# A running maximum in place of per-set partial sums in a cross-attention stage

**Trace summary.** How to read it: one execution, slowest core, us unless ns; L and a number is a source line. 1 busy time by engine, 2 the same in 40 slices (tenths; PEclk the granted TensorE clock), 3 DMA queues, 4 the chain that set the end, 5 groups by cost and what they waited for, 6 DMA issues and landing times. The chain is left out here.

```text
span 737.9 us, 12360 instructions
## 1 busy us (share of the span) xinstructions
PE 612.5 (83%) x4078; PEld 535.0 (73%) x4078; DVE 468.6 (63%) x1101; ACT 388.4 (53%) x752; POOL 358.5 (49%) x280
## 2 busy tenths in 40 slices
PE   3799988988998856749899999996697699899970
PEld 1598967876897756738678888875694598799960
DVE  5746485577558436752489999998458588433333
ACT  3466644654663513222489999987314406166620
POOL 2677655674775323322244455533175274235545
PEclk9899999999999985969999999999898999999995
DMA  8253432241537870002111111201334012436435
GB/s 295 71 214 120 202 135 114 114 155 72 223 118 179 100 109 21 1 8 85 58 37 37 36 36 36 78 1 58 121 146 171 1 58 92 149 97 227 157 112 149
DMA packets 28870, 77.34 MB, mean 105 GB/s; under 512 B 3776, under 2 KB 15744, under 8 KB 23968
## 3 DMA queue, kind: packets, MB, share of 16 engines
q1 hardware_dynamic: 27296, 72.66, 30.9%
q0 software_dynamic: 1536, 4.20, 2.1%
HBM read 60.92 MB, written 15.93 MB: 104 GB/s over the span
## 5 line engine op out<-in xcount | busy, mean ns | idle before, releaser
L352 POOL TENSOR_TENSOR cross_cNl<-sets_rawN,cross_cNh 128x1024 fp32r<-128x1024 f32 x32 | 77.2, 2414 | 48.0 <-ACT cross_cNh L303 47.6
L427 DVE TENSOR_TENSOR cross_ptl<-cross_pT,cross_pth 128x512 fp32r<-128x512 f32 x64 | 44.1, 690 | 85.8 <-ACT cross_pth L317 85.6
L345 POOL TENSOR_TENSOR sets_cTl<-sets_rawT,sets_cTh 128x1024 fp32r<-128x1024 f32 x30 | 72.8, 2427 | 48.1 <-ACT sets_cTh L296 47.7
L77 PE MATMUL cross_pO<-cross_cNh,cross_pth 128*128 128x256 f32 x256 | 79.1, 309 | 11.4 <-DVE cross_ptl L427 11.4
L1001 POOL TENSOR_SCALAR all_lent<-all_lent,heads_recip 128x256 f32<-128x256 f32 x90 | 46.2, 527 | 79.9 <-DVE heads_recip L1040 79.9
L330 ACT ACTIVATE cross_prob<-cross_pS,cross_negmax 128x1024 f32<-128x1024 f32 x32 | 35.7, 1115 | 85.0 <-DVE cross_negmax L442 83.3
L79 PE MATMUL cross_pO<-cross_cNh,cross_ptl 128*128 128x256 f32 x256 | 73.6, 288 | 0.0
L78 PE MATMUL cross_pO<-cross_cNl,cross_pth 128*128 128x256 f32 x256 | 73.6, 287 | 0.0
L954 ACT ACTIVATE all_lent<-all_lent,heads_negmax 128x256 f32<-128x256 f32 x128 | 63.2, 498 | 0.1
L77 PEld LDWEIGHTS cross_pO<-cross_cNh,cross_pth 128*128 128x128 f32 x256 | 49.6, 194 | 14.7 <-DVE cross_ptl L427 13.1
L77 PE MATMUL cross_pS<-sets_cTh,cross_qh 128*128 128x512 f32 x128 | 53.4, 417 | 5.8 <-DVE cross_ql L383 5.8
(11 more groups left out here) (300 smaller groups left out, 1998.9 us busy)
## 6 DMA issues: line engine op xcount, KB each, us to landing
sets_rawT<-ctxT SPq DMA_DIRECT2D x16, 1024.0 KB, 6.6
sets_rawN<-ctxN SPq DMA_DIRECT2D x16, 1024.0 KB, 4.9
bias_table<-cr_table SPq DMA_DIRECT2D x1, 4096.0 KB, 47.0
at_room<-fc SPq DMA_DIRECT2D x8, 512.0 KB, 4.0
exp_down_raw<-fc SPq DMA_DIRECT2D x8, 512.0 KB, 5.1
heads_bias<-bias_table SPq DMA_DIRECT2D x8, 384.0 KB, 3.3
places<-out_zeros SPq DMA_DIRECT2D x8, 320.0 KB, 8.3
all_x<-Wqk SPq DMA_DIRECT2D x8, 256.0 KB, 3.2
```

The lines of the kernel that those rows point to most:

```text
L77: pe.matmul(out, lhs[0], rhs[0], start=start, stop=False)
L345: pool.tensor_tensor(cT[i][1][:, :, cols], rawT[i][:, :, cols], cT[i][0][:, :, cols].bitcast(F32), ALU.subtract).then_inc(s["cTl_ok"], 1)
L352: pool.tensor_tensor(cN[i][1][:, rows, :], rawN[i][:, rows, :], cN[i][0][:, rows, :].bitcast(F32), ALU.subtract).then_inc(s["cNl_ok"], 1)
L427: dve.tensor_tensor(pt[u % 2][1][:, :, :], pT[u % 2][:, :, :], pt[u % 2][0][:, :, :].bitcast(F32), ALU.subtract).then_inc(s["ptl_ok"], 1)
```

**Timings so far.**

| what | us |
|---|---|
| time, median of 3 runs (lowest, highest) | 742.13 (741.77, 743.72) |
| span of the profiled execution | 737.9 |
| TensorE busy, share of the span | 612.5, 83% |
| VectorE busy | 468.6, 63% |
| ScalarE busy | 388.4, 53% |
| GpSimd busy | 358.5, 49% |
| issues of row-major context loads (L236) | 46.13, 59.16, 72.40, 86.56, 99.75, 121.53, 135.24, 149.41, 162.59, 184.40, 196.55, 210.71, 223.90 |
| last operation of VectorE in the stage (L405) | starts at 269.36 |
| first operation of TensorE in the mix stage | 272.72 |
| the mix stage's first cross-partition maximum on GpSimd (L506) | starts at 280.26 |
| table store (L241) | 47.0 from issue to landing |

**Task.**

```python
Sim = (encoder_hc @ w1)[:, :, None] + (decoder_hq @ w2)[:, None, :] \
      + einsum('bid,bjd->bij', encoder_hc * w3, decoder_hq) + b_sim[0]
A = softmax(Sim, axis=2)                     # over the 4096 context rows
hq_hat = einsum('bij,bjd->bid', A, decoder_hq)
Batt = softmax(max(Sim, axis=2), axis=1)
hc_bar = einsum('bi,bid->bd', Batt, encoder_hc)
...
hcq = concat([encoder_hc, hq_hat, encoder_hc * hq_hat, encoder_hc * hc_hat]) @ W_qv + b_qv
```

**Change tried.** The negated maximum of a part is the smaller of its own and of the one before it, for the same query tile. ScalarE computes, per part but a batch's first set, the factor by which the earlier sums shrink, VectorE updates the sum of exponentials and the accumulated product (the latter straight from PSUM), and ScalarE divides by the total at the batch's end. `join`, `part`, `wn` and the mix stage's own join go.

```diff
 # ScalarE, after the exponential of a part
+                        if part:
+                            act.activation(shrink[:, bass.ds(col, 1)], negmax[:, bass.ds(col - 1, 1)], ACT.Exp,
+                                           bias=negmax[:, bass.ds(col, 1)], scale=-1.0).then_inc(s["shrink_ok"], 1)
-                    if k == SLOTS + 6:
-                        wait_at(act, s["below_ok"], b, 1, 1)
-                        act.activation(w8[:, :, :], below[:, :, :], ACT.Exp).then_inc(s["w8_ok"], 1)
+                    if k >= 8 and k % 2 == 0 and (k - 8) // 2 // IT % CS == CS - 1 and not (last_batch and k - 8 >= SLOTS):
+                        n = (k - 8) // 2
+                        t = tile_of(b, n)
+                        wait_at(act, s["rtotal_ok"], b, IT, n // (IT * CS) * IT + n % IT + 1)
+                        wait_at(act, s["acc_ok"], b, SLOTS // 2, n + 1)
+                        act.activation(g.hq[:, t, :], g.hq[:, t, :], ACT.Copy,
+                                       scale=rtotal[:, bass.ds(t, 1)]).then_inc(s["hq_ok"], 1)
...
 # VectorE
-                def join(b, part_no):
...
-                    if k == SLOTS + 7:
-                        join(b, -1)
-                        if not last_batch:
-                            join(b, 0)
-                    if k > SLOTS + 7 and not last_batch:
-                        join(b, k - (SLOTS + 7))
...
                         dve.reduce_max(maxes[:, bass.ds(col, 1)], pS[:, it, :], AX.X).then_inc(s["maxed"], 1)
                         wait_at(dve, s["maxed"], b, SLOTS // 2, n + 1)
-                        dve.tensor_scalar(negmax[:, bass.ds(col, 1)], maxes[:, bass.ds(col, 1)], -1.0, None,
-                                          ALU.mult).then_inc(s["neg_ok"], 1)
+                        if part:
+                            wait_at(dve, s["neg_ok"], b, SLOTS // 2, n - 1)
+                            dve.scalar_tensor_tensor(out=now, in0=maxes[:, bass.ds(col, 1)], scalar=-1.0,
+                                                     in1=negmax[:, bass.ds(col - 1, 1)],
+                                                     op0=ALU.mult, op1=ALU.min).then_inc(s["neg_ok"], 1)
+                        else:
+                            dve.tensor_scalar(now, maxes[:, bass.ds(col, 1)], -1.0, None,
+                                              ALU.mult).then_inc(s["neg_ok"], 1)
+                        if part == CS - 1:
+                            wait_at(dve, s["neg_ok"], b, SLOTS // 2, n + 1)
+                            dve.tensor_scalar(g.rowmax[:, bass.ds(tile_of(b, n), 1)], now, -1.0, None, ALU.mult)
                     if k >= 7 and k % 2 == 1 and not (last_batch and k - 6 >= SLOTS):
...
+                        if part:
+                            factor = shrink[:, bass.ds(col, 1)]
+                            total = sums[:, bass.ds(col, 1)]
+                            wait_at(dve, s["exp_ok"], b, SLOTS // 2, n + 1)
+                            wait_at(dve, s["shrink_ok"], b, RISES, rises(n))
+                            if part > 1:
+                                wait_at(dve, s["total_ok"], b, RISES, rises(n) - 2)
+                            dve.scalar_tensor_tensor(out=total, in0=sums[:, bass.ds(col - 1, 1)], scalar=factor, in1=total,
+                                                     op0=ALU.mult, op1=ALU.add).then_inc(s["total_ok"], 1)
                         wait_at(dve, s["multiplied"], b, SLOTS, 2 * n + 2)
-                        dve.tensor_copy(part[:, it, st, :], pO[it][:, 0:D]).then_inc(s["part_ok"], 1)
-                    if k == SLOTS + 6:
-                        wait_at(dve, s["part_ok"], b, SLOTS // 2, SLOTS // 2 - 1)
-                        join(b, -2)
+                        if part:
+                            wait_at(dve, s["acc_ok"], b, SLOTS // 2, n - 1)
+                            dve.scalar_tensor_tensor(out=acc, in0=acc, scalar=factor, in1=pO[it][:, 0:D],
+                                                     op0=ALU.mult, op1=ALU.add).then_inc(s["acc_ok"], 1)
+                        else:
+                            dve.tensor_copy(acc, pO[it][:, 0:D]).then_inc(s["acc_ok"], 1)
+                        if part == CS - 1:
+                            wait_at(dve, s["total_ok"], b, RISES, rises(n))
+                            dve.reciprocal(rtotal[:, bass.ds(t, 1)], total).then_inc(s["rtotal_ok"], 1)
...
 # mix stage: TensorE, VectorE
-                pe.wait_ge(s["joined"], CS)
...
-                join(0)
...
-                join(1)
...
                 hq_parts(0)
-                join(2)
                 low_of_eh(0)
-                for c in range(3, CS):
-                    join(c)
                 hq_parts(1)
```

More of the change, by code:

```diff
@@ L202, in stage_cross @@
         sums = m.sb("sums", [P, B * IT * CS])
-        part, wn = g.part, g.wn
-        below, w8, wl = (m.sb(n, [P, IT, CS]) for n in ("below", "w8", "wl"))
-        total, rtotal = m.sb("total", [P, IT]), m.sb("rtotal", [P, IT])
+        shrink = m.sb("shrink", [P, B * IT * CS])
+        rtotal = m.sb("rtotal", [P, TT])
         names = ("q_raw_ok", "qh_ok", "ql_ok", "scored", "maxed", "neg_ok", "exp_ok", "turned", "pth_ok", "ptl_ok",
-                 "multiplied", "part_ok", "cNh_ok", "cNl_ok", "below_ok", "w8_ok",
-                 "join", "ew1_ok")
+                 "multiplied", "acc_ok", "cNh_ok", "cNl_ok", "shrink_ok", "total_ok", "rtotal_ok", "hq_ok", "ew1_ok")
         s = {n: m.sem(n) for n in names}
@@ L211, in stage_cross, with cols_of, tile_of, rises @@
         PRO = 11
+        RISES = IT * (CS - 1)
+        def cols_of(b, n):
+            st, it = n // 2, n % 2
+            return (b + st // CS) * (IT * CS) + (it * CS + st % CS), st % CS
+        def tile_of(b, n):
+            return (b + n // (IT * CS)) * IT + n % 2
+        def rises(n):
+            return n // (IT * CS) * RISES + max(n % (IT * CS) - 1, 0)
         def passes(slot):
@@ L264, in slot @@
                         if half == 0:
-                            wait_at(pe, s["part_ok"], b, SLOTS // 2, v // 2 - 1)
+                            wait_at(pe, s["acc_ok"], b, SLOTS // 2, v // 2 - 1)
                         for r in range(4):
@@ L328, in slot @@
                         wait_at(act, s["turned"], b, SLOTS, max(2 * n - 6, 0))
-                        col = (b + st // CS) * (IT * CS) + (it * CS + st % CS)
+                        col, part = cols_of(b, n)
                         act.activation(prob[st % 2][:, it, :], pS[:, it, :], ACT.Exp, bias=negmax[:, bass.ds(col, 1)],
                                        accum_out=sums[:, bass.ds(col, 1)]).then_inc(s["exp_ok"], 1)
-                    if k == SLOTS + 6:
-                        wait_at(act, s["below_ok"], b, 1, 1)
-                        act.activation(w8[:, :, :], below[:, :, :], ACT.Exp).then_inc(s["w8_ok"], 1)
+                        if part:
[8 more added lines that the diff above has]
+                                       scale=rtotal[:, bass.ds(t, 1)]).then_inc(s["hq_ok"], 1)
                 high_of_q(0, 0)
@@ L438, in slot @@
                         wait_at(dve, s["scored"], b, SLOTS, 2 * n + 2)
-                        col = (b + st // CS) * (IT * CS) + (it * CS + st % CS)
+                        col, part = cols_of(b, n)
+                        now = negmax[:, bass.ds(col, 1)]
                         dve.reduce_max(maxes[:, bass.ds(col, 1)], pS[:, it, :], AX.X).then_inc(s["maxed"], 1)
                         wait_at(dve, s["maxed"], b, SLOTS // 2, n + 1)
-                        dve.tensor_scalar(negmax[:, bass.ds(col, 1)], maxes[:, bass.ds(col, 1)], -1.0, None,
-                                          ALU.mult).then_inc(s["neg_ok"], 1)
+                        if part:
[6 more added lines that the diff above has]
+                                              ALU.mult).then_inc(s["neg_ok"], 1)
@@ L444, in slot @@
+                        if part == CS - 1:
+                            wait_at(dve, s["neg_ok"], b, SLOTS // 2, n + 1)
+                            dve.tensor_scalar(g.rowmax[:, bass.ds(tile_of(b, n), 1)], now, -1.0, None, ALU.mult)
                     if k >= 7 and k % 2 == 1 and not (last_batch and k - 6 >= SLOTS):
                         n = (k - 7) // 2
-                        st, it = n // 2 % CS, n % 2
-                        wait_at(dve, s["multiplied"], b, SLOTS, 2 * n + 2)
-                        dve.tensor_copy(part[:, it, st, :], pO[it][:, 0:D]).then_inc(s["part_ok"], 1)
@@ L449, in slot @@
-                    if k == SLOTS + 6:
-                        wait_at(dve, s["part_ok"], b, SLOTS // 2, SLOTS // 2 - 1)
-                        join(b, -2)
+                        it = n % 2
+                        col, part = cols_of(b, n)
+                        t = tile_of(b, n)
+                        acc = g.hq[:, t, :]
+                        if part:
[7 more added lines that the diff above has]
```

(5 more changed lines are left out.)

**Predicted.** TensorE was taken to set the pace where the change acts, with the stage ending at the bias-table store. 742 - 18 (two joins) + 12 (waits for GpSimd and small exponentials) = 736 us, between 721 and 753.

**After the run.** Run time went up by 0.59%.

The changed kernel takes 745.93 us (744.70 to 747.52, 6 runs) against 741.76 us (738.63 to 743.72, 6 runs) measured with it: ratio 1.0059, 95% interval 1.0045 to 1.0072. It is slower by 0.6%, about 4 us: little, but the fastest of its runs is slower than the slowest of the kernel before. The profiled executions have spans of 743.0 and 737.9 us.

A forecast was written before the change was run, and what follows sets the result against it.

The forecast's parts named there:

- where the stage ends: Cross stage: it ends with the bias-table store, issued at 225.30, landing 47.0 us later; only joins before 225 move it.
- the third join: Batch 3 of the cross stage: this join is hidden, so removing it gains nothing; likewise the mix stage's last one.
- the gain: Two joins ahead of the table store, on VectorE between steps TensorE waits for: about 9 us each, 18 us saved.
- the mechanism of the loss: VectorE's negated maximum gets a second SBUF input and so waits until the end of GpSimd's own operation.
- the size of the wait: 18 parts before the store: 0.4 to 1.5 us excess each, 7 to 27 us in all, likeliest near 12.
- the stated range: Whole kernel's time: between 721 and 753 us; faster 0.55, same 0.12, slower 0.33.
- contrary case: Every negated maximum waits for a whole GpSimd operation: 1.5 us a part, 18 parts, 27 us, time 751 us.
- an even mixture: After a stalled part, the next negated maximum may slip through between two GpSimd operations or lose a whole 2.4 us.
- The operation at 80.97 us: Negated maximum in the old trace: with two inputs it would wait until 82.41, 1.4 us.

**Why the prediction was wrong: the mechanism was right, the wait was sized at half.**

**The main cause.** The change took out two joins' worth of time and put in a wait that costs a little more. The running negated maximum reads two tensors in SBUF, 128x1 each, and waits until GpSimd's operation in progress is over: 1644 ns in the mean of 24, against 154 ns for the form with one input in the kernel before. With that one operation rewritten, so that the earlier maximum comes in as a per-partition scalar, and all else of the change kept, it took 214 ns and the kernel 725.7 us: 2.3% faster than the kernel before, measured with it, instead of 0.6% slower.

**The account**, at the point that carries the whole program, the issue of the bias-table store:

| kernel | store issued at, us | step, us |
|---|---|---|
| before | 225.30 | |
| before, without the join | 207.46 | -17.84, the two joins ahead of the store |
| changed, negated maximum with one tensor input | 210.04 | +2.58, the remaining work of the change |
| changed | 229.14 | +19.10, the wait for GpSimd |

The steps add up to the 3.84 us by construction, and their sizes hold for this order: with the joins kept, the second input alone moved the store by 12.98 us and not by 19.10. With the negated maximum rewritten the next stage's first load came 45.3 us behind the store's issue, in the other kernels 47.0 to 47.4; why is not shown.

**Right: where the stage ends.** It was forecast that the stage ends with the landing of the bias-table store and that only what comes ahead of its issue counts. After the change the last operation of the stage on ScalarE starts at 266.10, and TensorE's next stage begins at 276.19, when the store has landed; the store's issue moved by 3.84 us, the median time by 4.17. What comes behind the next stage's first load took 466.9 us beside 465.2 before. So taking out the third join, and the last batch's in the next stage, brought nothing.

**Right: the gain.** Two joins were put at 18 us, twice 9. The two batches with a join, from which that was read, were 62.84 and 61.31 us against 53.6, which gives 16.9; rounding up was lucky there. With the join alone taken out, the store came 17.84 us earlier and the time was 724.2 us against 743.3.

On VectorE the joins were themselves in large part the same kind of wait. Timelines of GpSimd and VectorE in the kernel before, in a join and (last line) in the mix stage:

```profile
99.56 2.37 POOL L345 TENSOR_TENSOR sets_cTl<-sets_rawT,sets_cTh 128x1024 fp32r<-128x1024 f32 x1
...
99.78 2.57 DVE L412 TENSOR_SCALAR cr_hq<-cr_part,cr_wn 128x256 f32 x2
...
108.40 3.08 DVE L414 SCALAR_TENSOR_TENSOR cr_hq<-cr_part,cr_wn,cr_hq 128x256 f32 x2
...
272.87 0.61 DVE L632 TENSOR_SCALAR cr_hq<-cr_part,cr_wn 128x256 f32<-128x256 f32 x2
```

The pair that takes 2.57 us beside GpSimd takes 0.61 with GpSimd idle, and the pair that takes 3.08 takes 0.87 in the mix stage. Over the operations of that join that ran beside GpSimd the excess comes to about 8.2 us, an estimate from such rows; how much of it TensorE waited for is not shown.

**Right: the mechanism of the loss.** It was forecast that the second SBUF input makes the negated maximum wait for GpSimd, from an operation of 128x8 that took 2.22 us in the old trace. It does, to within 0.02 us of the end of GpSimd's operation, and with the second input alone added the kernel before went from 743.3 to 754.8 us. The Trainium skill, "SBUF — State Buffer", section "Who interferes with whom", says that a VectorE instruction with two SBUF inputs contends with a GpSimd instruction that reads SBUF, over a shared pair of ports that is an exclusive lock; the trace agrees, with 106.40 to 108.78 against GpSimd's end at 108.77.

**Wrong: the size of the wait.** A part is one set of context rows against one tile of queries. The excess was put at 0.4 to 1.5 us for each of 18 parts and "likeliest near 12" in all, on the ground that after a stalled part the next one may slip through between two GpSimd operations. The term measured 19.10 us, about 1.0 for each of the 19 two-input operations that start before 227 us, and the other new work 2.58, so 21.7 in place of 12. The measured time lies within the stated range, but on the other side of the kernel before.

Of the six negated maxima of the second batch that have two inputs, four took nearly a whole GpSimd operation (2.38, 2.39, 2.26 and 2.35 us), the first took 1.68, and the sixth came when only about 0.4 us of one were left and took 0.40. The timelines show a lock of phases. Once a negated maximum has waited, ScalarE works without a pause (108.93 to 113.18), its copies let GpSimd's two operations follow each other directly, and the next negated maximum comes 0.02 to 0.15 us behind the start of the second. It waits for nearly all of its 2.4 us, and ScalarE is late again: it stands idle for 3.57 us until 116.75. A part in the lock takes 7.82 us, and a whole batch 60.58 instead of 53.23. The first batch falls into the lock only at its fourth two-input operation (1.53, 0.16 and 1.53 us before that). The prediction named this pattern as its contrary case, at 27 us, but took an even mixture as likeliest with no row for it. With 21.7 for 12 the sum is 742 - 18 + 21.7 = 745.7, close to the measured time. (That the lock comes from this loop is read from the timelines; no run shifted the phase by itself.)

Two readings under that term were off as well, with little effect on the sum. The operation at 80.97 us in the old trace, from which a wait of 1.4 us was worked out, belongs to a batch's first set and keeps its one input; at 94.00, the next one that gets a second input, GpSimd's operation has the same 1.4 us left (93.04 + 2.39 = 95.43). And 19 of the operations that get a second input start ahead of the store in the old trace, not 18.

**Not the cause.** The exponential for the shrinking factor (24 times 0.28 us), the final scaling on ScalarE (8 times 0.50) and the accumulation out of PSUM (475 ns instead of the copy's 417) are together in the 2.58 us. They were not parted further; in time the kernel with all of them and the one without a join differ by 1.5 us, with overlapping intervals. Nor is it TensorE's clock: the granted clock was 1.00, the level of 2.4 GHz, in a locked batch (91.47 to 152.03) as in the same batch with the negated maximum rewritten (88.03 to 141.52).

**What to carry to other kernels.**

Before a two-input VectorE operation is put between a reduction and what waits for it, look at what GpSimd does at that moment: in these runs the operation's size did not decide what it cost, what it waited for did. A value of one number per partition can often come in as the scalar operand; on 128x1 elements that form took 0.21 us where the other took 1.64. That form is no guarantee for larger tensors: the old kernel's pair of 128x256 with a scalar operand waited for GpSimd too, 2.57 us in place of 0.61. And where two engines follow each other's rhythm, do not price a wait by the mean of possible phases: work out which phase the delay itself leads to.

**What the runs showed of the hardware.**

- A VectorE operation on 128x1 elements with two inputs in SBUF lasted up to 2.41 us while GpSimd subtracted two 128x1024 tensors, and in the kernel before, with the second input added, 0.16 us at 111.27, where GpSimd stood idle until 114.29.
- On 128x1 elements a per-partition scalar in SBUF beside one tensor input did not wait: 212 to 216 ns in all 24 cases of the rewritten negated maximum, 23 of them wholly within an operation of GpSimd's. On 128x256 it did: the first of the join's pair at 99.78 in the kernel before took 2.31 us, 0.35 with GpSimd idle in the mix stage.
- An operation with one input in PSUM and one in SBUF did not wait: 676 to 694 ns in all 64 subtractions of turned probabilities of the changed kernel, some 30 of them wholly within an operation of GpSimd's.
- A two-input operation that came shortly before the end of one GpSimd operation got through ahead of the next: in the changed kernel a negated maximum at 47.83 took 0.16 us, GpSimd's operation ending at 47.95 and its next one recorded from 47.89. One at 106.40, 0.03 us behind the start of the second, took 2.38.
